# Renewing an expert's two weight matrices at two separate releases, with the expert numbers read ahead of the wait

### What does this kernel compute?

```python
B, S, D, H, G, E = 8, 256, 192, 768, 4, 4
h = embed_table[x] @ proj_up.T                       # tokens, width 192
h = h + linear_attention(layernorm(h))
x = layernorm(h)
pg = softmax(x @ Wg + bg); gw, gi = top_k(pg, 2)     # 2 of 4 groups
pe = softmax(x @ We[g] + be[g]); ew, ei = top_k(pe, 1)   # 1 of 4 experts in each group
h1 = gelu(x @ W1[g, e] + b1[g, e])                   # 192 -> 768
oe = h1 @ W2[g, e] + b2[g, e]                        # 768 -> 192
out = sum over the chosen (g, e) of gw * ew * oe
h = h + layernorm(out @ Wp + bp) * gamma + beta
```

### Which lines change?

`load` is cut in two functions, one for W1 and the bias, one for W2. `renew` first reads the two expert numbers, then waits for `gelu_done` of the tile that had the slot, and issues W1 and the bias; then it waits for `down_mm` of the same tile and issues W2. The third register load in a renewal is gone: `new` is handed on. In the branch where nothing is loaded, `w1_in` is raised ahead of the wait for `down_mm` and `w2_in` behind it. Two semaphores, `w1_free` and `w2_free`, are raised behind the waits, and nobody waits for them. The initial loads of slots 0 to 3 keep their order.

```diff
-            def load(t, u):
-                e = sp.value_load(expert[0:1, bass.ds(t, 1)], min_val=0, max_val=EX - 1)
+            def load_w1(e, u):
                 for n in range(2):
                     sp.dma_start(W1_s[u]...).then_inc(w1_in[u], 16)
                 ...
                     sp.dma_start(b1_s[u]...).then_inc(w1_in[u], 16)
+
+            def load_w2(e, u):
                 sp.dma_start(W2_s[u]...).then_inc(w2_in[u], 16)
 
             for t in range(SLOTS):
                 if t == SLOTS - 2:
                     sp.wait_ge(pool_passed, 2)
-                load(t, t)
-
-            def renew(t, v):
+                e = sp.value_load(expert[0:1, bass.ds(t, 1)], min_val=0, max_val=EX - 1)
+                load_w1(e, t)
+                load_w2(e, t)
+
+            def renew(t, v, free):
 
                 new = sp.value_load(expert[0:1, bass.ds(t, 1)], min_val=0, max_val=EX - 1)
                 old = sp.value_load(expert[0:1, bass.ds(t - SLOTS, 1)], min_val=0, max_val=EX - 1)
+                sp.wait_ge(gelu_done, free)
+                sp.sem_inc(w1_free, 1)
                 with sp.If(new != old):
-                    load(t, v)
+                    load_w1(new, v)
+                    sp.wait_ge(down_mm, free)
+                    sp.sem_inc(w2_free, 1)
+                    load_w2(new, v)
                 with sp.Else():
                     sp.sem_inc(w1_in[v], LOAD1)
+                    sp.wait_ge(down_mm, free)
                     sp.sem_inc(w2_in[v], LOAD2)
 
             def body(t, u):
-                sp.wait_ge(down_mm, t)
-                renew(t + SLOTS - 1, (u + SLOTS - 1) % SLOTS)
+                renew(t + SLOTS - 1, (u + SLOTS - 1) % SLOTS, t)
...
                     with sp.If(used > i * SLOTS + u + SLOTS - 1):
-                        sp.wait_ge(down_mm, i * SLOTS + u)
-                        renew(i * SLOTS + u + SLOTS - 1, v)
+                        renew(i * SLOTS + u + SLOTS - 1, v, i * SLOTS + u)
```

More of the change, by code:

```diff
@@ L304, in lm_tower @@
             "xs_mm", "xs_ev", "up_mm", "gelu_done", "down_mm", "y_ev"))
+        w1_free, w2_free = sem("w1_free"), sem("w2_free")
         moe_done, y_half, pe_passed = sem("moe_done"), sem("y_half"), sem("pe_passed")
```

### Where does the old version spend its time?

One profiled execution on the slowest core, in us unless ns is written; L12 is line 12 of the kernel. 1 busy time (PEld: TensorE's weight loads), 2 busy tenths in 40 slices (PEclk: granted clock), 3 DMA queues, 4 the chain that ended last, 5 costly groups with the idle time before them and its releaser, 6 DMA issues.

```text
span 302.2 us, 8685 instructions
## 1 busy us (share of the span) xinstructions
PE 244.6 (81%) x3013; PEld 226.6 (75%) x3013; DVE 135.4 (45%) x498; ACT 112.8 (37%) x416; POOL 127.4 (42%) x142
## 2 busy tenths in 40 slices
PE   7899972304669987999999999998999899759960
PEld 6667751003569977999999999997998899758750
DVE  7538888799612333223322332231332232303795
ACT  4355564200014342433444244333334244406960
POOL 5775530847594432453355344533444342210000
PEclk9999999555759999999999999999999999966995
DMA  3312440415998595299936428399149430048022
GB/s 75 78 30 55 111 104 1 117 41 106 265 247 210 128 227 147 84 205 221 215 88 142 143 78 165 122 237 219 48 115 251 136 81 26 26 130 302 26 79 105
DMA packets 55034, 39.20 MB, mean 130 GB/s; under 512 B 30130, under 2 KB 52164, under 8 KB 55012
## 3 DMA queue, kind: packets, MB, share of 16 engines
q1 hardware_dynamic: 50004, 26.51, 38.0%
q0 software_dynamic: 5008, 12.43, 14.3%
HBM read 30.36 MB, written 8.55 MB: 129 GB/s over the span
## 4 chain that ended last, share of the span: by engine, by line
PE 46%; issue 17%; DVE 15%; DMA 8%; POOL 6%; ACT 5%; SPq 2%; POOLq 0%; DVEq 0%; ACTq 0%
PE pA L1205 18%; PE pY L1218 15%; DMA b_s<-in_L_ffn_b_dram 4%; POOL y_rows L505 3%; POOL xg L499 3%; DMA xg<-x_rows,token_of 2%; PE pA L1144 2%; DVE ys L997 2%; PE pY L1128 2%; DVE ys L892 2%; PE pX L1192 2%; DVE ys L1002 1%; PE pY L1129 1%; PE pY L1072 1%; DMA ys<-y_rows 1%
## 5 line engine op out<-in xcount | busy, mean ns | idle before, releaser
L644 ACT ACTIVATE hT<-pA,b_s 128x128 f32<-128x128 f32 x234 | 64.6, 374 | 126.7 <-PE pA L1205 126.7
L1205 PE MATMUL pA<-xs,W_s 64*128 64x128 f32 x1404 | 90.2, 279 | 8.5 <-issue 4.5
L1205 PEld LDWEIGHTS pA<-xs,W_s 64*128 64x128 f32 x1404 | 84.6, 192 | 9.7 <-issue 9.7
L1218 PE MATMUL pY<-W_s,hT 64*128 64x192 f32 x936 | 83.8, 323 | 1.0 <-DVE yo L961 1.0
L1218 PEld LDWEIGHTS pY<-W_s,hT 64*128 64x128 f32 x936 | 76.5, 187 | 1.1 <-issue 1.1
L505 POOL DMA_INDIRECT y_rows<-yo,dest_of x39 | 38.5, 987 | 90.8 <-DVE yo L961 90.8
L959 DVE COPY yo<-pY 128x192 f32<-128x192 f32 x39 | 14.0, 358 | 117.7 <-PE pY L1218 117.7
L499 POOL DMA_INDIRECT xg<-x_rows,token_of x41 | 39.8, 972 | 15.5 <-issue 12.0
L948 DVE COPY xs<-pX 128x192 f32<-128x192 f32 x82 | 25.3, 349 | 11.5 <-PE pX L1192 8.5
L454 POOL TENSOR_SCALAR x<-h,mu,rs 128x192 f32<-128x192 f32 x16 | 16.6, 1046 | 18.4 <-DVEq L851 10.3
L1192 PEld LDWEIGHTS pX<-ident,xg 64*128 64x128 f32 x246 | 16.2, 140 | 5.2 <-issue 5.2
(11 more groups left out here) (243 smaller groups left out, 270.6 us busy)
## 6 DMA issues: line engine op xcount, KB each, us to landing
W_s<-in_L_ffn_W_dram SPq DMA_DIRECT2D x30, 288.0 KB, 5.4
W_s<-in_L_ffn_W_dram SPq DMA_DIRECT2D x15, 576.0 KB
x_rows<-x SPq DMA_DIRECT2D x16, 192.0 KB, 2.6
ys<-y_rows SPq DMA_DIRECT2D x8, 384.0 KB, 6.6
out_dram<-ys SPq DMA_DIRECT2D x8, 192.0 KB, 1.9
xg<-x_rows,token_of POOLq DMA_INDIRECT x41
y_rows<-yo,dest_of POOLq DMA_INDIRECT x39, 2.4
emb<-n_L_tok_embed_table_dram,ids POOLq DMA_INDIRECT x16, 2.4
```

Source lines behind the costliest of these rows:

```text
L644: ins = nc.scalar.activation(hT[v][:, j * P:(j + 1) * P], units(v, j), ACT.Gelu, bias=b1_s[u][:, j:j + 1])
L1205: mm = pe.matmul(units(v, n * HB + j), W1_s[u][rows, g, j * P:(j + 1) * P], xs[v][rows, g, :], start=(g == 0 and j == 0), stop=(g == DG - ...
L1218: mm = pe.matmul(pY[n][:, 0:D], hT[v][rows, j * P:(j + 1) * P], W2_s[u][rows, j, :], start=(j == 0), stop=(j == HC - 1))
```

### How long did it take before?

| | |
|---|---|
| time, median of 3 runs | 303.0 us (301.83 to 304.6) |
| the profiled execution's own time | 304.05 us |
| its span, first to last instruction | 302.2 us |
| mean granted TensorE clock over the span | 0.914 |
| PE busy | 244.6 us (81%) |
| loop over the tiles in the trace | from about 84 to 268 us |

### What happened to the run time?

New time over old: 0.970, so faster.

| | before | after |
|---|---|---|
| median of 4 runs | 303.8 us (301.83 to 306.76) | 294.0 us (293.09 to 295.84) |
| the profiled execution's own time | 304.05 us | 294.89 us |
| its span | 302.2 us | 293.1 us |
| `up` of tile 1 to `up` of tile 38 | 165.20 us | 155.66 us |
| late tiles in it | 10, together 9.7 us | 1, 0.40 us |

The ratio of the times is 0.970, with an interval of 0.966 to 0.974: 3.0% faster.

A forecast was written before the change was run, and what follows sets the result against it. PE was taken to bound the kernel, with 9.9 us of loop stalls ahead of `up` at tiles renewing W1 and the bias. All stalls -9.9, added waits and increments 0: 303.0 - 9.9 = 293.1 us, range 291.4 to 297.0.

The forecast's parts named there:

- The bound: PE's loop, tile 1 to tile 38: stalls ahead of `up` at renewed tiles cost 9.9 us, 165.2 against 155.3.
- The release moves one step forward: SP's renewal for tile T: W1's real release becomes D(T-5), the end of `down` of tile T-5, instead of D(T-4).
- none at the GELU wait: SP in the changed profile: waits nearly all at the W2 wait for `down`, none at the GELU wait.
- SP's own time: SP from the end of `down` of tile T-5 to W1's issue: 2.4 us single, 3.1 second of a pair.
- W2 right behind `down`: W2's issue in a renewal: 0.2 us behind the end of a `down`, where before it came 4.1 us behind.
- Slack: Time between W1 and bias landing and their use: 3.4 to 2.3 us single, 1.0 to 2.6 second of a pair.
- the second W1's own issue: Pairs of renewals: landing counted from the second W1's issue, at the latest + 12.4 of 12.6 us, no stall.
- the pair's pace: Tiles 5 and 6: 14.1 us from first W1 issue, so tile 6's W1 at 111.0, needed 112.0, 1.0 us room.
- Crowding (1): Rival at tiles 6, 27 and 33: landings stretch beyond the slack, 295.6 to 298.1 us; chance 0.09.
- the unnamed waits are PE's own (2): Rival at W1's matmuls: unnamed waits could be PE fetching its loop, the change does nothing, 303 us; chance 0.03.
- SP's branches (3): Rival at the jump out of the longer If/Else ending each tile: costs more than loads gave, up to 316 us; chance 0.02.
- The number: Whole kernel: median forecast 293.1 us, from 303.0 less 9.9; profiled execution 294.1 us, from 304.05 less 9.9.

The follow-up runs named there:

- the delay kernel: Changed kernel with four further register reads (2.2 us) ahead of W1's issue in a renewal; 298.8 us in 2 runs, ratio 0.989.
- the kernel with the reads ahead alone: Expert numbers read ahead of the wait and third read gone, but W1, bias and W2 all wait for `down`; 297.0 us, ratio 0.987 to before.
- the one with the delay ahead of W2: Changed kernel with four further register reads (2.2 us) ahead of W2's issue in a renewal, not W1's; 295.2 us in 2 runs, ratio 0.966.
- with the third read gone: Kernel before with only the third register read of a renewal taken away; 304.7 us median of 8 against 305.4, ratio 0.988.
- delay experiment: Changed kernel with eight further register reads (4.5 us) ahead of W1's issue in a renewal; 326.9 us median of 5, ratio 1.067.
- the gate ahead of slot 1: Changed kernel with the wait for POOL's first two gathers ahead of slot 1's initial loads instead of slot 2's; 298.8 us median, ratio 0.984.

### Why was the prediction right, step by step?

*The bound.* "The stalls of the whole loop cost 9.9 us": measured 9.54 gone. 0.40 us of tile 33's lateness is not W1's. It stands at the same place in every profile in which tile 33's W1 was in time (0.40 to 0.44 us), and there PE leaves its `Fori` for the loop with conditions. Rows of after there: `up` of tile 32, `down` of tile 31, `turn` of tile 34, `up` of tile 33, with no wait shown at any.

```profile
222.56 2.25 PE L1213 MATMUL pA<-xs,W_s 64*128 64x128 f32 x36
224.62 2.14 PE L1226 MATMUL pY<-W_s,hT 64*128 64x192 f32 x24
226.70 0.40 PE L1200 MATMUL pX<-ident,xg 64*128 64x64 f32 x6
227.16 2.28 PE L1213 MATMUL pA<-xs,W_s 64*128 64x128 f32 x36
```

I had booked it to W1. This is the term that was mis-sized, by 0.4 us. What in the change of loops takes it (the read of the number of tiles, the conditions, a fetch of the loop) no run tells.

*The release moves one step forward.* Right: SP waits for D(T-5) on behalf of tile T-1 and then finds the GELU semaphore raised. SP's waits in after (lines 409 and 404 are the two `down` waits, 400 the instruction behind the GELU wait):

```profile
SPq L409 <- PE pY L1226: 49.8, 24, 3.3
...
SPq L404 <- PE pY L1226: 2.1, 5, 0.6
SPq L400 <- ACT hT L652: 1.9, 1, 1.9
```

I had said "none at the GELU wait"; there is one, of 1.9 us. It is the first call of `renew` (for tile 4, which loads nothing), with no `down` wait in front of it. SP's order is not what makes the step forward: by the prediction's rows GELU of tile T-4 is done 0.3 us before D(T-5), so the new release would lie a tile earlier even for an SP that stood free.

*SP's own time.* The forecast was 2.4 us from D(T-5) to a single W1 and 3.1 for the second of a pair in the loop. Measured: 1.6 to 2.1 for singles, 2.5 to 2.8 for tiles 33 and 27, 2.2 for tile 6. From SP free to the next W1 across a loop end it is 191.82 - 189.55 = 2.27 us (2.97 before; 2.3 to 2.4 forecast). A single comes sooner than that, I take it because the branch without loads costs less than the one with loads; no run measures the branches apart.

*W2 right behind `down`.* Forecast 0.2 us; measured 0.16 to 0.29 at nine of the eleven tiles, and 0.50 and 0.92 at tiles 33 and 27, where SP was still at W1. `down` waited for no weight in any experiment.

*Slack.* "3.4 to 2.3 us" for a single: four reads (2.2 us) are hidden in the delay kernel. For a pair I gave two sums, one from the second W1's own issue and one from the pair's pace. The first is of no use at tile 6: the kernel with the reads ahead alone and the one with the delay ahead of W2 issue tile 6's W1 within 0.5 us of each other and differ by 2.24 us. The second, 14.1 us from the first W1's issue, holds to 1 us: 14.5, 13.9 and 15.0 us in the kernels with the reads ahead, with four reads and with the third read gone. By it the slack in after is some 113.48 - 98.26 - 14.1 = 1.1 us, as forecast (1.0), and 0.2 us by the longest of them. The DMA share of after agrees with the forecast: it falls 1.0 us before `up` of tile 6, and 0.8 and 0.9 us before tiles 27 and 33. (The range "1.0 to 2.6 us" was too narrow by its own terms: 12.4 of 12.6 leaves 0.2.) The Trainium skill (DMA: Bandwidth & Descriptors, Issuing engines are not separate DMA queues) says that transfers of all queues run on the same 16 DMA engines and interleave. The trace fits that: in this stretch before, the share of those engines' time was 0.91. Which transfer takes time from which, no run separates.

*The rivals.* Crowding (1) did not come in the changed kernel, but it does with less: with the reads alone it eats a third of the gain (and the clock behind it a sixth), so it was the right rival. That the unnamed waits are PE's own (2) is wrong: all 4.5 us of them are gone, and the 0.4 us at tile 33, which are PE's own, stood in none of them. Of SP's branches (3) the 2.27 us across the loop end show nothing. The Trainium skill (Runtime: NRT & Kernel Launch, Instruction fetch mechanics) says that a taken branch to a target outside the current pages stalls for a fetch; SP's loop shows no such stall here.

*The number.* 293.1 us forecast, 294.0 measured with the later median of before 0.8 us higher; the gain was 9.9 forecast, 9.2 in the profiled executions and 0.030 x 303.8 = 9.1 by the ratio.

**What I had wrong in kind** is the price of a stall. I priced it by its length, when stands of PE ahead of `up` of 2.05 us and more were followed, in six cases of seven, by matmuls at half the clock. In before the longest was 1.59 us, with nothing behind it, so the sum did not feel it. That was luck, as nothing in the prediction asked for it. The delay experiment did feel it, and my forecast for its stretch missed by 22 us, together with SP's backlog.

### What carries over to other kernels?

When one queue renews several buffers in turn, look at what its next wait really waits for: here the new wait for GELU found its semaphore raised, SP's real wait was the one for the tile before, and the release moved a whole tile. Count the slack of back-to-back loads from the first transfer of the group too, not from the issue of the last alone; and of two edits that both shorten the same stall, measure each alone, since their gains overlap (half and all, not half and half).

### What did the runs show of the hardware?

- TensorE's clock behind a short stand. Ahead of `up`, from tile 1 on, stands of 2.05, 2.15 and 4.33 us were followed by 36 matmuls in 3.91, 3.84 and 4.21 us in place of 2.26; the granted clock read 0.50 behind each of them. Stands of up to 1.59 us (before) and one of 1.78 us (the gate ahead of slot 1) had no such follow-up, and one of 2.23 us, in the kernel with only the third read gone, hadn't either, in its timeline of PE:

```profile
117.30 2.28 PE L1204 MATMUL pA<-xs,W_s 64*128 64x128 f32 x36 [2.23 <-issue]
```

  Length alone doesn't tell it; what else does stays open.
- Three transfers of 576 KB (W1, W2 and the next tile's W1), with the gathers and scatters and the last W2 beside them, took 12.1 to 15.0 us from the first's issue to the use of the third, where that use was late and the second W1 left 4.3 to 7.3 us behind the first (the bias issued last). At tiles 5 and 6 it was 13.9 to 15.0 us with the second W1 issued 4.3 to 6.5 us behind the first; the longest goes with the soonest second issue (4.25 us behind), the shortest with the latest. With the second W1 9.1 to 9.5 us behind (eight reads) it was 16.2 to 16.5 us.
- A weight load of 64 x 128 f32 that reads every third column took 261 ns in place of 191 (the mean of 1404).
